# Routing ahead of reciprocals, second biases earlier, expert tiles behind outputs in a transformer layer on one core

## What was changed

Six edits, which all concern the last quarter of the program:

- VectorE's polynomial thirds stand ahead of their step's reciprocal. The choice of experts and the shares move one step later, to steps 57 and 58, and ahead of the reciprocal.
- The up weights are loaded and split earlier, in steps 52 to 60. The ups move one step later, to steps 61 to 66, and behind that step's output and values.
- The second biases of rows 0 to 3 are loaded into a place of their own (the second half of `hT_lo`, where rows 4 to 7 later have polynomial work) and added in steps 61 to 64, one row a step. The table for all rows is still loaded, for rows 4 to 7.
- The polynomials of rows 4 to 7 are VectorE's alone, six operations each, and start in steps 65 and 66.
- ScalarE's pieces of the polynomials come earlier: row 4's in step 64, ahead of the first expert functions. Row 4's first piece waits for the four early bias sums (`s_b2_sum`).
- The transposes of the second half use two banks in turn, and stand earlier on TensorE.

```diff
-UP_STEPS = ((54, 54, 55, 56), (57, 58, 58, 59), (56, 57, 59, 60))
+UP_STEPS = ((53, 54, 55, 55), (56, 57, 58, 59), (52, 54, 59, 60))
-UPS_AT = {60 + u: (u,) for u in range(6)}
+UPS_AT = {61 + u: (u,) for u in range(6)}
...
-        b2_sum = sb("b2_sum", C, at=at_QT)
+        b2_sum = [h2[1], sb("b2_sum", C, at=at_QT)]
-        H_BANK, G_BANK = 2, 3
+        H_BANKS, G_BANK = (2, 3), 2
...
-            for i in range(CHUNK["U", 1, 0], APART):
+            for i in range(CHUNK["U", 1, 0], UPS_READY):
+                load(i)
+            sp.wait_ge(s_piece, len(PIECES))
+            for e in range(NE):
+                sp.dma_start(spare_v[:, e, HB:], b2[e].rearrange("(b t) -> b t", t=P).partition_broadcast(P)).then_inc(s_b2_first, 16)
+            for i in range(UPS_READY, APART):
                 load(i)
...
                 if r == HB:
                     act.wait_ge(s_piece, len(PIECES))
+                    act.wait_ge(s_b2_sum, HB)
...
                 if n == 64:
+                    terms(4)
                     for i in range(0, 6):
                         apply(i)
                 if n == 65:
-                    terms(4)
-                    for i in range(6, 12):
+                    terms(5)
+                    apply(6)
+                    apply(7)
+                if n == 66:
+                    terms(6)
+                    for i in range(8, 12):
                         apply(i)
-                if n == 66:
-                    terms(5)
-                    terms(6)
             for i in range(APART, len(CHUNKS)):
                 split_hi(i)
+            terms(7)
...
-            def poly(r):
-                ...
...
-                if live(n):
-                    invert(n)
                 for p in ropes[1:]:
                     rope(*p)
-                for u in UPS_AT.get(n - 1, ()):
-                    add_b1(u)
-                for r in turned_in(n):
-                    h2T_evacuate(r)
                 for r in range(HB):
                     if n - prep_at(r) in (1, 2, 3):
                         poly_third(r, n - prep_at(r) - 1)
+                if n == LOGIT_STEP + 2:
+                    route_experts(0)
+                if n == LOGIT_STEP + 3:
+                    route_shares(0)
+                if live(n):
+                    invert(n)
...
-                if n == 66:
-                    poly(4)
+                if n in (65, 66):
+                    for i in range(3):
+                        poly_third(n - 61, i)
             add_item(63)
-            poly(5)
+            for i in range(3):
+                poly_third(6, i)
+            add_b1(5)
             add_b1(6)
             a_lo(0)
             a_lo(1)
+            h2T_evacuate(4)
             add_b1(7)
-            h2T_evacuate(4)
-            poly(6)
-            poly(7)
             h2T_evacuate(5)
+            poly_third(7, 0)
+            poly_third(7, 1)
+            h2T_evacuate(6)
             add_expert(0)
             a_lo(2)
+            poly_third(7, 2)
...
             def add_b2(r):
-                if r % HB == 0:
+                half = r // HB
+                if r == 0:
+                    pool.wait_ge(s_b2_first, 16 * NE)
+                    pool.wait_ge(s_h2_hi, HB)
+                    pool.wait_ge(s_abs, HB)
+                if r == HB:
                     pool.wait_ge(s_b2, 16)
-                    pool.wait_ge(s_share, r // HB + 1)
-                    pool.wait_ge(s_poly, HB + r)
+                    pool.wait_ge(s_poly, B)
+                pool.wait_ge(s_share, half + 1)
...
-                if n == 66:
-                    even_half(4)
-                    even_half(5)
+                if 61 <= n < 61 + HB:
+                    add_b2(n - 61)
             for i in range(APART, len(CHUNKS)):
                 split_lo(i)
-            even_half(6)
-            even_half(7)
-            for r in range(B):
+            for r in range(HB, B):
                 add_b2(r)
...
-                for u in UPS_AT.get(n, ()):
-                    up(u)
                 if live(n - 3):
                     output(n - 3)
                 if live(n - 2):
                     values(n - 2)
+                for u in UPS_AT.get(n, ()):
+                    up(u)
             up(6)
             turn(0)
             turn(1)
             h2_transposes(4)
+            h2_transposes(5)
             up(7)
+            h2_transposes(6)
             down(0)
```

More of the change, by code:

```diff
@@ L595, in h2T_evacuate @@
                     act.wait_ge(s_h2T, r - HB + 1)
-                from_ = bank(NUMBER["H", r, 0] % RING if r < HB else H_BANK)
+                from_ = bank(NUMBER["H", r, 0] % RING if r < HB else H_BANKS[r % 2])
                 if r > 0:
@@ L684, in _ @@
                 if n == 65:
-                    terms(4)
-                    for i in range(6, 12):
+                    terms(5)
[4 more added lines that the diff above has]
+                    for i in range(8, 12):
                         apply(i)
-                if n == 66:
-                    terms(5)
-                    terms(6)
             for i in range(APART, len(CHUNKS)):
                 split_hi(i)
+            terms(7)
             a_hi(0)
             a_hi(1)
-            terms(7)
             h2T_evacuate(4)
-            for i in range(12, 18):
+            h2T_evacuate(5)
+            h2T_evacuate(6)
+            for i in range(12, 16):
                 apply(i)
             a_hi(2)
-            h2T_evacuate(5)
+            apply(16)
+            apply(17)
             a_hi(3)
-            h2T_evacuate(6)
+            h2T_evacuate(7)
+            a_hi(4)
             for i in range(18, 24):
                 apply(i)
-            h2T_evacuate(7)
-            for u in range(4, 7):
-                a_hi(u)
+            a_hi(5)
+            a_hi(6)
             route_exp(1)
@@ L949, in add_item @@
                 dve.tensor_tensor(row, bank(Y_BANK), row, ALU.add).then_inc(s_acc, 1)
-            def poly(r):
-                dve.wait_ge(s_quad, 2 * r + 1)
-                to, sq = h2_of(r), square_of(r)
-                link(dve.tensor_tensor(to, to, sq, ALU.mult))
-                link(dve.scalar_tensor_tensor(out=to, in0=to, scalar=coef[:, 3:4], in1=sq, op0=ALU.add, op1=ALU.mult))
-                link(dve.scalar_tensor_tensor(out=to, in0=to, scalar=coef[:, 1:2], in1=row_of(r), op0=ALU.add, op1=ALU.mult))
-                dve.wait_ge(s_even, r - HB + 1)
-                dve.scalar_tensor_tensor(out=to, in0=even_of(r), scalar=coef[:, 0:1], in1=to,
-                                         op0=ALU.add, op1=ALU.add).then_inc(s_poly, 1)
             for n in range(FIRST, LAST):
@@ L1006, in _ @@
                         poly_third(r, n - prep_at(r) - 1)
+                if n == LOGIT_STEP + 2:
[4 more added lines that the diff above has]
+                    invert(n)
+                for r in turned_in(n):
+                    h2T_evacuate(r)
                 if n == GATE_STEP:
@@ L1146, in add_b2 @@
                     e = load_chosen(pool, u)
-                    link(pool.tensor_tensor(b2_sum[:], b2_bc[:, bass.ds(e * C, C)],
-                                            shares[:, u:u + 1].to_broadcast([P, C]), ALU.mult))
-                    ins = pool.tensor_tensor(row, row, b2_sum[:], ALU.add)
+                    b2_row = b2_bc[:, bass.ds(e * C, C)] if half else spare[:, bass.ds(e * (B * P) + HB * P, C)]
+                    link(pool.tensor_tensor(b2_sum[half][:], b2_row, shares[:, u:u + 1].to_broadcast([P, C]), ALU.mult))
+                    ins = pool.tensor_tensor(row, row, b2_sum[half][:], ALU.add)
                     if u % TOP == 0:
@@ L1286, in h2_transposes @@
                 else:
[L1287 to L1288 removed]
+                    to = H_BANKS[r % 2]
+                    pe.wait_ge(s_free, len(PIECES)) if r < HB + 2 else pe.wait_ge(s_h2_lo, r - HB - 1)
                 for k in range(KT):
```

38 lines of the change are left out of this document (13 added, 25 removed).

## What the kernel has to compute

```python
x = x + attn(cond(x, itok, W, b, lora_As, lora_Bs), Wq, Wk, Wv, Wo, bo)
x = x + ffn(polyval(coeffs[::-1], x), gate_w, gate_b, w1, b1, w2, b2)

def ffn(h, ...):                       # h: 8 rows of 128 tokens
    text, vision = mean(abs(h[:, 38:])), mean(abs(h[:, :38]))
    gate = softmax([h, text / (vision + 1e-8)] @ gate_w + gate_b)
    top_val, top_idx = top_k(gate, 2); top_val /= sum(top_val) + 1e-8
    expert(e, h) = act[e](h @ w1[e] + b1[e]) @ w2[e] + b2[e]   # tanh, gelu, silu
    out += top_val[..., i] * expert(top_idx[:, 0, i], h)       # i = 0, 1; the expert by the row's first token
```

## Where the time went without the edit

| what | value |
|---|---|
| median of three runs | 767.54 us (767.24 to 770.18) |
| the profiled execution: its time, its span | 767.91 us, 766.1 us |
| busy: TensorE, VectorE, ScalarE, GpSimd | 722.9, 422.7, 443.3, 537.0 us |
| TensorE busy, 0 to 574 us | 563.65 us (8.46 of the rest is the start) |
| TensorE busy, 574 to 612 us | 23.31 us, granted clock 0.87 |
| TensorE busy, 612 to 652 us | 40.00 us, granted clock 0.95 |
| TensorE busy, 715 to 766 us | 47.84 us, granted clock 1.00 |
| mean length: VectorE, 128x512 with one operand in PSUM (L949) | 0.689 us |
| mean length: one head's exponential (L666) | 0.391 us |

### Its profile

How to read it: one execution, slowest core, us unless ns; L and a number is a source line. 1 busy time by engine, 2 the same in 40 slices (tenths; PEclk the granted TensorE clock), 3 DMA queues, 4 the chain that set the end, 5 groups by cost and what they waited for, 6 DMA issues and landing times.

```text
span 766.1 us, 11881 instructions
## 1 busy us (share of the span) xinstructions
PE 722.9 (94%) x3733; PEld 609.1 (80%) x3733; DVE 422.7 (55%) x703; ACT 443.3 (58%) x1116; POOL 537.0 (70%) x437
## 2 busy tenths in 40 slices
PE   5999999999999999999999999999997499859998
PEld 4788888888888888888888888888786388637786
DVE  3643554455555445555444768778688334685433
ACT  4445556566566666655566566776654526754453
POOL 4569879677769977965667678788975716797440
PEclk9999999999999999999999999999999899988999
DMA  7514012111232321311111111122232302200001
GB/s 212 177 59 173 1 29 69 42 42 42 62 83 66 88 76 56 83 55 29 28 29 56 42 43 41 56 70 70 70 112 81 99 27 74 92 0 29 29 15 42
DMA packets 52335, 48.76 MB, mean 64 GB/s; under 512 B 4195, under 2 KB 38899, under 8 KB 52275
## 3 DMA queue, kind: packets, MB, share of 16 engines
q1 hardware_dynamic: 51554, 47.15, 20.8%
q10 hardware_dynamic: 432, 0.59, 0.2%
q0 software_dynamic: 288, 0.27, 0.1%
HBM read 45.90 MB, written 2.10 MB: 63 GB/s over the span
## 4 chain that ended last, share of the span: by engine, by line
PE 68%; DVE 12%; ACT 7%; issue 5%; POOL 4%; SPq 2%; DMA 1%; ACTq 0%; POOLq 0%; DVEq 0%
PE psum L1190 17%; PE psum L1192 17%; PE psum L1191 17%; PE psum L1312 6%; PE psum L1380 3%; PE psum L1382 3%; PE psum L1381 3%; PE psum L1299 3%; ACT probs L666 3%; DVE neg_max L982 1%; POOL W_lo L1081 1%; DVE router L850 1%; DVE probs L977 1%; DVE pT_lo L969 1%; DVE oT_lo L966 1%
## 5 line engine op out<-in xcount | busy, mean ns | idle before, releaser
L666 ACT ACTIVATE probs<-probs,neg_max 128x128 f32<-128x128 f32 x256 | 99.8, 391 | 145.2 <-DVE neg_max L982 145.2
L1081 POOL TENSOR_TENSOR W_lo<-raw,W_hi 128x512 fp32r<-128x512 f32 x132 | 171.8, 1323 | 15.6 <-ACT W_hi L533 15.6
L1162 POOL TENSOR_TENSOR probs<-probs,row_inv 128x512 f32<-128x512 f32 x64 | 69.1, 1080 | 146.4 <-DVE row_inv L813 146.3
L1190 PE MATMUL psum<-hT_hi,W_hi 128*128 128x512 f32 x320 | 130.4, 408 | 0.0
L1192 PE MATMUL psum<-hT_hi,W_lo 128*128 128x512 f32 x320 | 125.5, 392 | 0.0
L1191 PE MATMUL psum<-hT_lo,W_hi 128*128 128x512 f32 x320 | 125.0, 391 | 0.0
L1190 PE MATMUL psum<-W_hi,oT_hi 128*128 128x512 f32 x256 | 102.6, 401 | 10.6 <-DVE oT_lo L966 7.0
L1111 POOL TENSOR_TENSOR rot_s<-rot_s,tables 128x512 f32<-128x512 f32 x80 | 107.0, 1338 | 5.7 <-ACT rot_s L562 5.6
L949 DVE TENSOR_TENSOR acc<-psum,acc 128x512 f32<-128x512 f32 x64 | 44.1, 689 | 115.4 <-PE psum L1192 115.1
L1191 PE MATMUL psum<-W_lo,oT_hi 128*128 128x512 f32 x256 | 101.9, 398 | 0.0
L1192 PE MATMUL psum<-W_hi,oT_lo 128*128 128x512 f32 x256 | 101.6, 397 | 0.0
(11 more groups left out here) (202 smaller groups left out, 1538.3 us busy)
## 6 DMA issues: line engine op xcount, KB each, us to landing
raw<-in_L_attn_Wq SPq DMA_DIRECT2D x48, 256.0 KB, 2.8
raw<-in_L_attn_Wo SPq DMA_DIRECT2D x48, 256.0 KB, 2.8
raw<-in_L_ffn_w SPq DMA_DIRECT2D x20, 256.0 KB, 2.6
raw<-in_L_attn_Wk SPq DMA_DIRECT2D x12, 256.0 KB, 2.8
raw<-in_L_attn_Wv SPq DMA_DIRECT2D x12, 256.0 KB, 2.8
acc<-in_x SPq DMA_DIRECT2D x4, 512.0 KB, 5.8
out<-acc SPq DMA_DIRECT2D x8, 256.0 KB, 2.0
b_bc<-in_L_ffn_b SPq DMA_DIRECT2D x2, 768.0 KB, 5.4
```

The costliest lines, as they stand in the source:

```text
L666: ins = act.activation(probs[q][:, r * P:(r + 1) * P], probs[q][:, r * P:(r + 1) * P], ACT.Exp, bias=neg_max[:, col:col + 1], accum_out=ro ...
L1081: pool.tensor_tensor(packed_view(lo, kind), split_view(raw_of(i), kind), packed_view(hi.bitcast(F32), kind), ALU.subtract).then_inc(s_lo, 1)
L1162: pool.tensor_tensor(v, v, row_inv[:, q * REP:(q + 1) * REP].unsqueeze(2).to_broadcast([P, REP, P]), ALU.mult).then_inc(s_probs, 1)
L1190: pe.matmul(to, s_h, m_h, start=first and i == 0, stop=False)
```

## Measured

New time over old: 0.9952, so close to no change.

The changed kernel takes 764.9 us (median of 7 runs, 763.56 to 765.51), the kernel before beside it 768.6 (7 runs): a ratio of 0.9952, with a 95% interval of 0.9942 to 0.9961. It is 0.5% faster: 3.7 us less, where the prediction had 0.3, and within what the prediction counted as no change. The profiled execution took 763.56 us, its span is 761.5 (before: 767.91 and 766.1).

What follows compares the result with a forecast made beforehand. TensorE's work bounds the kernel to 574 us, then its waits (29.4 us). Some 17 us gained early go in a 27 us wait at output 62; ninth up 714.8 for 715.11, total -0.3: 767.6 us, eight-in-ten range 758 to 775.

Steps and rivals of the forecast that it cites:

- Reciprocals: Steps 57 and 58: moved routing is cheap; step 58's reciprocal at 585.6 instead of 592.50, output 56 at 590.9 instead of 597.70.
- rival 3: Routing at step 58 meets a busy GpSimd: shares take 8 us, reciprocal 5.8 us later, 773 us; chance 0.06.
- The slow restart at output 56: At output 56 TensorE stands 2.2 us, then restarts at its lower clock level and loses 1.7 us more.
- Ups: First up moves behind values 59, reached at 607.1 after the last split at 605.0: 7.5 us wait hidden, 2 to spare.
- The chain of GpSimd: From step 61's reciprocal through four early bias rows, GpSimd works 41.8 us without a gap, ending at 649.3.
- What waits: ScalarE's row 4 activation waits for the fourth bias row; output 62 starts at 659.1 instead of 652.17, TensorE standing 27 us.
- From there to the ninth up: Output 62 to the ninth up takes 55.7 us, with 3.3 us waiting at up 7; ninth up at 714.8, not 715.11.
- the 0.7 at the last transposes: Behind output 62: polynomial 7, now cut in three pieces, holds the last transposes 0.7 us.
- Two partial gains of rival 1: No slow start at 590.9, 1.7 us less; bias passes at shown durations, 6.5 us less; together 759 us.
- rival 1: The early gain arrives: without ScalarE's wait output 62 comes at 635.7, total 744 us; chance 0.22, all but 0.03 partial.
- Rival 2: GpSimd falls behind before the routing through two more splits in steps 52 and 53: 772 us at 2.5 lag; chance 0.17.

Runs made afterwards that it cites:

- Experiment 3: Changed kernel with VectorE's reciprocals again ahead of its polynomial thirds and of the first routing, whose halves are back a step earlier: 774.49 us.
- experiment 7: Changed kernel with the first six up-projections a step earlier again, ahead of their step's output, and up 5's bias added within the steps: 773.2 us.
- Experiment 1: Changed kernel with three buffers placed elsewhere, so that only row 6's first activation waits for the fourth early bias row: 750.16 us.
- experiment 2: Changed kernel with GpSimd's bias rows 2 and 3 ahead of the pairs of down splits of steps 63 and 64: 757.09 us.
- experiment 4: Changed kernel with the first four rows' second biases again added behind the last down splits, from the one table: 749.31 us.
- experiment 11: Changed kernel with the table that spreads the up-weight splits over the steps put back to that of the kernel before: 765.41 us.
- experiment 5: Changed kernel with the bias of up-projection 5 ahead of row 6's polynomial on VectorE instead of behind it: 762.45 us.
- experiment 8: Changed kernel with early second biases undone, up 5's bias ahead of row 6's polynomial, and two expert functions behind output 62's cast: 747.15 us.
- experiment 10: Changed kernel, early biases undone, last down splits behind polynomial 6, polynomials 4 and 5 behind output 63's lower half, some ScalarE work later: 746.43 us.
- experiment 12: Changed kernel, early biases undone, last down splits behind polynomial 6, last piece of polynomial 7 ahead of the first expert sum: 746.22 us.
- experiment 6: Changed kernel with one wait added, so that GpSimd starts the last four down splits only when row 6's polynomial is done: 759.31 us.

## Looking back

### Why the prediction was right, and where it was wrong

Its mechanism, an early gain spent in one wait of ScalarE on GpSimd, is what the runs show. The forecast was 2.3 us too high at the median (767.2 for 764.9, near the lower end of its range of 764 to 771), and 4.0 against the profiled execution (767.6 for 763.56), where three terms of the sum carry nearly all of it: -1.7, -2.9 and +0.8.

- **Reciprocals: right.** Step 58's at 585.6 was measured at 585.56, and rival 3 (a busy GpSimd) didn't occur. There was some luck in it: GpSimd ended its work of step 57 at 583.79 and not at 583, when the shares had already begun (583.45), but none of their operations was lengthened. Experiment 3 prices this edit: 9.6 us when undone.
- **The slow restart at output 56: wrong.** The step said that TensorE would stand 2.2 us and lose 1.7 more. It stood 1.77 us and its matmuls ran at full speed (granted clock 1.00), so the prediction's sentence that TensorE starts again at the lower level after a wait doesn't hold for every wait. Step 60 came at 594.26 instead of 596.0, and everything up to GpSimd's chain with it.
- **Ups: right.** The 7.5 us wait is hidden with the 2 us to spare that were reckoned (last split done at 603.18, first up at 605.19), and comes back as 7.52 in experiment 7.
- **The chain of GpSimd: right in its place, mis-sized.** 41.8 us were summed, 38.9 measured: a row costs 5.64 us and not 6.28, since the gap stands between its two passes alone. I had taken the spacing of 3.14 for both: with it the sum was 41.8, and by durations 35.3. Measured, a first pass has 3.16 and a second 2.48, so the chain lies between. The Trainium skill, "Perfetto Trace Analysis", section "GPSIMD Engine Instruction", advises to time GpSimd by start-to-start spacing and not by the reported duration. The trace agrees where the spacing is that of the same two instructions; the one of the earlier trace rows, where another pass follows, was too long for a pass with the next step's work behind it.
- **What waits: right.** ScalarE waits for the fourth row, and three terms and six functions stand ahead of output 62's cast. Experiments 1 to 4 show it from four sides: the long wait goes when ScalarE needn't wait (1) or the early biases go (4), shrinks by what leaves GpSimd's chain (2), and stays when the chain starts later, so that output 62 moves with it (3). Output 62 came at 654.02 instead of 659.1, behind a wait of 23.9 us and not 27.
- **From there to the ninth up: 56.5 us for 55.7.** Four of polynomial 6's six operations ran long beside the splits, not three, so up 7 waits 4.35 us instead of 3.3, and its slow restart costs 2.3 us (5.24 for 2.97), not 1.7. Output 62's restart costs 1.4 (4.40 for 2.97) instead of 1.7, and the 0.7 at the last transposes was 0.72. Together these are 1.4 us more; the sum is off by 0.8, so the work itself was 0.6 less than I made it.
- **Rivals.** Two partial gains of rival 1 are what came: the missing restart whole (1.7), the shorter passes with 2.9 of 6.5. Its full form, 744, was called nearly excluded, and rightly for this kernel. Experiment 1 gives it by other places for three buffers: output 62 then comes at 634.75, where the rival had 635.7, but the time is 750.2, not 744, since output 63 waits next. Rival 2 didn't occur: TensorE has no wait over 0.35 us between 400 us and output 56, and experiment 11 shows no cost.

By part, undone one at a time: reciprocals +9.6 us, ups +8.3, the table of up weights none that can be told, early biases -15.6. That the first two reach the end only through the chain that the last one makes, so that the parts don't add, is argued and not shown: no run undoes them without the early biases. Nor was any of the other edits (polynomials on VectorE alone, ScalarE's pieces earlier, two transpose banks) undone alone, so what each is worth stays open.

### What to carry to other kernels

Work that is moved to an idle engine is free only if nobody waits for it: here a buffer placed where later work lies tied ScalarE, and through its queue TensorE, to 38.9 us of GpSimd. Look for what is written next at the address that the moved work reads, then sum the chain of the engine that frees it. And where three engines hand work on at every step, one wait taken away moves the bound to the next instruction in some engine's order, as experiments 5, 8, 10 and 12 show, so sum the busiest engine's work of the stretch before counting a wait as a gain.

### What the runs showed of the hardware

I had expected a wait of a certain length to have a price. Behind 2.76 us of waiting TensorE runs at full speed in one kernel and at half speed in another; the timeline and the stretch of output 56 in experiment 11:

```profile
590.24 0.47 PE L1189 MATMUL psum<-W_hi,oT_hi 128*128 128x512 f32 x1 [2.76 <-issue]
```

```profile
590.24:593.24 3.00, 3.00 (x13) 2.48 (x14) 0.18 (x1) 1.36 (x6) 3.00 (x3) 1.00 0.59 140
```

and the stretches of outputs 62 and 63 in experiment 1, of which the second followed on that wait, and the first had already run slowly behind a wait of 3.42 us:

```profile
634.75:639.12 4.37, 4.37 (x13) 3.52 (x14) 4.33 (x5) 2.80 (x5) 4.29 (x5) 0.67 0.50 135
645.29:650.78 5.49, 5.49 (x13) 4.38 (x14) 5.42 (x6) 1.59 (x3) 4.74 (x4) 0.50 0.34 132
```

Ahead of its wait TensorE was busy without a stop in both: in experiment 11 at a granted clock of 1.00 for the 12 us from 575 on, in experiment 1 for 7.8 us, of which 4.4 at 0.67 and the rest at 1.00. So the length of the wait alone doesn't tell the price; what does was not tried. The other surprise is that contention costs both sides: in experiment 6 the polynomial gained 3.5 us (7.8 to 4.3) and the four splits 1.7 (6.72 to 5.01) from standing apart.
